# One fused pass for edge scores, softmax and sums, with ScalarE weighing two tiles of every group and POOL two

## The chip, the cores and the metric

The kernel runs on 1 core of one Trainium2 chip. The time is the device time of one execution in microseconds. A core has five engines with a queue each: TensorE (PE, its weight loads are PEld), VectorE (DVE), ScalarE (ACT), GpSimd (POOL), and SyncE (SP), which here only issues transfers. They run side by side and wait for each other by semaphores.

## The reference

One layer over 6250 nodes and 100000 edges, sorted by target: a graph attention part, a linear attention ("mixer") part, and a feed-forward part with eight experts.

```python
edge_index = jnp.stack([src, dst])
xn = _layernorm(x, axis=-1)
x = x + gnn(xn, edge_index, edge_type_64, ...) + mix(xn[None], Wqkv, Wout, bout)[0]
x = x + ffn(_layernorm(x, axis=-1)[None], ...)[0]

# gnn: H = 4 heads of D = 64
Q, K, V = (enh @ W + b for W, b in ...)        # (6250, 4, 64) each
mod_k = K[src] + 0.2 * rel_w[edge_relations][:, None, :]
scores = jnp.einsum('ehd,ehd->eh', Q[dst], mod_k) / D ** 0.5
seg_max = jax.ops.segment_max(scores, dst, num_segments=N)
ex = jnp.exp(scores - seg_max[dst])
denom = jax.ops.segment_sum(ex, dst, num_segments=N)
agg = jax.ops.segment_sum((ex / denom[dst])[:, :, None] * V[src], dst, num_segments=N)
out = where(deg > 0, agg, V) @ Wo + bo         # then a layer norm with the residual
# mix: per head, dots = k^T v over all nodes (k, v normed), out = q @ dots / n, then Wout
```

## The kernel before, in words

The nodes stand in blocks of 128 rows; 49 of them hold real nodes. Everything is float32 except one-hot masks and the queries, which are kept as three bfloat16 parts that add up to the float32 value. The program runs stage after stage, with a barrier between two; inside a stage each engine has its own queue, written out by hand, and the loops are hardware loops over unrolled bodies.

- stage_project norms the nodes, multiplies them with Wq, Wk, Wv and stores key and value rows side by side (kv_d, 512 values a node). The queries stay in SBUF.
- stage_tiles cuts the sorted edges into tiles of 128, so that no tile crosses a node block: up to 832 tiles (104 rows of 8), each with its source nodes, its targets within the block and its relation types. It also makes a list of 440 items, pairs of neighbouring tiles of one block.
- stage_scores works groups of four tiles, over a ring of eight groups. POOL gathers the key and value rows of four tiles by four indirect transfers (L721). PE makes the relation part of the key (L858) and the query row of each edge (L867), by matmuls with one-hot weights. VectorE adds the relation to the key (L771), multiplies by the query (L776) and reduces over the 64 values of a head (L781); it also builds the one-hots from broadcast rows (L730, L732). ScalarE copies the scores away (L671), writes the gather's indices (L654) and issues the store of the value half of the rows to v_d (L662), because the ring slot is used again. POOL's next gather into the slot waits for that store (v_out). Beside this, once every four groups, one node block of the mixer: PE multiplies its rows with Wk and Wv of the mixer (L824), the engines norm them, and PE and VectorE add the block to the dots (L820, L738).
- stage_softmax turns all scores so that tiles lie along the free axis, finds the largest score of each target with scans forth and back (L1103, L1105) and a small chain over the 104 rows, takes exponentials and turns them back. Beside it, PE turns the dots into one matrix z (L983, L1045) and multiplies 24 of the 49 node blocks with it (L994; MIXED, quads 3 to 8).
- stage_aggregate loads the value rows of each item from v_d again, ScalarE and POOL multiply them by the exponentials (L1248, L1275; POOL has three of four tiles, in every fourth group two), VectorE builds float32 one-hots of the targets (L1309), PE sums (L1362) and VectorE adds the result to the block's row of sums (L1333), which lies in SBUF.
- stage_nodes divides by the denominators, multiplies with Wo, adds the mixer, norms, and runs the first feed-forward layer; it is planned by quads of four blocks. For the quads outside MIXED it makes the mixer product itself (L1780). stage_tail gathers nodes by expert and runs the second layer.

The loop of POOL in the score pass, whose waits set the order of the gathers:

```python
with pool.Fori(0, RTURNS) as i:
    for g in range(RING):
        pool.wait_ge(S["index_ready"], i * RING + g + 1)
        pool.wait_ge(v_out[g], i * 16)
        pool.wait_ge(S["key_added"], i * RING + g + 1)
        ...
        for b in range(GROUP):
            nc.gpsimd.indirect_dma_start(out=kv[:, g * GROUP + b, :], ...)
```

## Time and profile before

| what | value |
|---|---|
| time, median of 3 executions | 2430.98 us (2426.83 to 2432.63) |
| span of the profiled execution | 2688.0 us |
| PE busy | 2053.3 us (76%) |
| VectorE busy | 1812.8 us (67%) |
| POOL busy | 1455.5 us (54%) |
| ScalarE busy | 866.2 us (32%) |
| moved by DMA | 649.78 MB, mean 242 GB/s |

The profile is of one execution, and that one took 257 us longer than the median of the executions that were only timed. Busy time counts the instructions of an engine without register, branch, semaphore and DMA-issuing ones. The ends of matmuls are modelled. "remote" as the reason of a wait means a transfer whose issuer the profile does not name there; "issue" is time in which the engine waited for nothing that the profile shows. A group whose line says (+1 forms) mixes shapes in its mean.

### The profile page before, as it was taken

What the parts mean: (1) busy time and instruction counts of PE and PEld (TensorE: products, weight loads), DVE (VectorE), ACT (ScalarE), POOL (GpSimd) and SP (SyncE); (2) the same over time, 40 slices, a digit from 0 to 9 for tenths busy, and PEclk for the clock granted to TensorE, in tenths of its full rate; (3) what the DMA queues carried; (4) which work ended last, traced back from release to release, by engine and by line L of the source; (5) the groups of instructions that cost most, each with busy time, mean ns of one, the idle gap of its engine ahead of it and who ended that gap; (6) DMA issues with size and microseconds to landing.
All of it is one profiled execution on the core that took longest, in us unless ns stands there. A gap on an engine that the chain in (4) does not pass through costs nothing. (4 is left out here: it accounts for less than half of the span.)

```text
span 2688.0 us, 50400 instructions
## 1 busy us (share of the span) xinstructions
PE 2053.3 (76%) x11356; PEld 1424.0 (53%) x11357; DVE 1812.8 (67%) x3157; ACT 866.2 (32%) x2796; POOL 1455.5 (54%) x1358
## 2 busy tenths in 40 slices
PE   8945666666666666665666679999987999969997
PEld 4523443443443344343344457777775556558886
DVE  6864677777777777777777878788878787441121
ACT  4530111101101111111111267777763555542221
POOL 4646556666566566566566237777766444113432
PEclk9976777777777777777777889999999999989999
DMA  6648888888888888888889958888864463375441
GB/s 217 224 149 258 272 283 285 282 295 285 287 286 289 288 284 289 287 283 289 291 281 288 248 206 291 280 280 276 281 216 136 143 224 132 120 275 181 167 159 61
DMA packets 388110, 649.78 MB, mean 242 GB/s; under 512 B 40234, under 2 KB 235950, under 8 KB 387924
## 3 DMA queue, kind: packets, MB, share of 16 engines
q1 hardware_dynamic: 200132, 277.43, 31.4%
q0 software_dynamic: 77824, 262.55, 31.1%
q10 hardware_dynamic: 110096, 109.07, 11.6%
q8 instruction: 32, 0.52, 0.1%
q14 instruction: 26, 0.21, 0.0%
HBM read 471.00 MB, written 178.83 MB: 242 GB/s over the span
## 5 line engine op out<-in xcount | busy, mean ns | idle before, releaser
L721 POOL DMA_INDIRECT s_kv<-kv_d,s_index x832 | 792.6, 953 | 528.7 <-issue 230.3
L867 PE MATMUL s_q_ps<-q,s_is_dst 128*128 x2496 | 426.5, 319 | 240.8 <-issue 217.0
L867 PEld LDWEIGHTS s_q_ps<-q,s_is_dst 128*128 128x128 bf16 x2496 | 262.0, 110 | 350.8 <-issue 279.0
L1362 PE MATMUL a_sum_ps<-a_w,a_is_dst 128*128 128x260 f32 x1760 | 403.1, 387 | 20.6 <-DVE sums L1333 11.9
L771 DVE TENSOR_TENSOR s_key<-s_kv,s_rel_ps 128x1024 f32<-128x1024 f32 x208 | 252.6, 1214 | 241.3 <-remote 233.4
L1275 POOL TENSOR_TENSOR a_w<-a_v,a_w 128x512 f32<-128x512 f32 x220 | 299.3, 1366 | 165.9 <-ACT a_w L1232 107.1
L1362 PEld LDWEIGHTS a_sum_ps<-a_w,a_is_dst 128*128 128x128 f32 x1760 | 328.0, 191 | 95.7 <-issue 25.1
L776 DVE TENSOR_TENSOR s_key<-s_key,s_q_ps 128x1024 f32<-128x1024 f32 x208 | 253.9, 1221 | 95.5 <-remote 76.2
L671 ACT COPY scores<-s_part 128x32 f32 (+1 forms) x104 | 22.6, 218 | 864.0 <-DVE s_part L781 716.2
L1248 ACT ACTIVATE a_w<-a_v,a_w 128x64 f32<-128x64 f32 x1100 | 285.7, 335 | 3.6 <-DMA a_v<-v_d 3.6
L1309 DVE SCALAR_TENSOR_TENSOR a_is_dst<-node_of,first_node,a_col_ps 128x256 f32<-128x256 f32 x440 | 208.6, 475 | 82.7 <-PE a_sum_ps L1362 64.9
L781 DVE TENSOR_REDUCE s_part<-s_key 128x16 f32<-128x1024 f32 x208 | 253.7, 1220 | 10.7
L820 PE MATMUL s_mv_ps<-s_mixed 128*128 128x128 f32 x416 | 107.9, 441 | 184.4 <-issue 121.0
L2140 PE MATMUL e_y_ps<-wd,e_ht 128*128 x896 | 204.1, 382 | 10.7 <-ACT e_ht L2001 10.7
L820 PEld LDWEIGHTS s_mv_ps<-s_mixed 128*128 128x128 f32 x416 | 92.6, 327 | 211.0 <-issue 138.0
L858 PEld LDWEIGHTS s_rel_ps<-rel,s_is_kind 64*128 64x128 bf16 x2496 | 103.0, 103 | 167.7 <-issue 167.2
L1333 DVE TENSOR_TENSOR sums<-sums,a_sum_ps 128x260 f32 x440 | 183.2, 416 | 7.5 <-PE a_sum_ps L1362 6.9
L1795 PE MATMUL h_h_ps<-n_x2t,h_w 128*128 128x512 f32 (+1 forms) x416 | 187.2, 573 | 0.2 <-ACT h_ht L1559 0.2
L2140 PEld LDWEIGHTS e_y_ps<-wd,e_ht 128*128 128x128 f32 x896 | 166.7, 191 | 34.3 <-issue 13.7
L858 PE MATMUL s_rel_ps<-rel,s_is_kind 64*128 64x64 bf16 x2496 | 135.5, 203 | 54.3 <-issue 51.2
L2093 DVE TENSOR_TENSOR e_y<-e_y_ps,bd 128x256 f32<-128x256 f32 x56 | 23.6, 421 | 217.9 <-PE e_y_ps L2140 126.6
L1953 POOL DMA_INDIRECT e_xh<-xh_d,near x56 | 53.5, 955 | 139.4 <-DVE e_res L2097 101.3
(308 smaller groups left out, 2879.8 us busy)
## 6 DMA issues: line engine op xcount, KB each, us to landing
a_v<-v_d SPq DMA_DIRECT2D x440, 256.0 KB, 3.7
v_d<-s_kv ACTq DMA_DIRECT2D x208, 512.0 KB
s_local<-local_d SPq DMA_DIRECT2D x106, 256.0 KB
xh_d<-h_hid SPq DMA_DIRECT2D x24, 1024.0 KB, 7.5
s_kind<-type_d SPq DMA_DIRECT2D x212, 64.0 KB
s_kv<-kv_d,s_index POOLq DMA_INDIRECT x832
kv_d<-pkv SPq DMA_DIRECT2D x50, 256.0 KB, 2.0
wd<-in_L_ffn_Wd SPq DMA_DIRECT2D x8, 1024.0 KB, 11.9
```

What stands on the lines that cost most here:

```text
L721: nc.gpsimd.indirect_dma_start(out=kv[:, g * GROUP + b, :], out_offset=None, in_=R["kv"], in_offset=bass.IndirectOffsetOnAxis(ap=index[:, ...
L771: nc.vector.tensor_tensor(by_head(key[:, b]), by_head(kv[:, g * GROUP:(g + 1) * GROUP, 0:C]), rel_ps[b][:, 0:GROUP, None, :].broadcast_to( ...
L776: nc.vector.tensor_tensor(key[:, b], key[:, b], q_ps[b][:], ALU.mult).then_inc(S["qr_free"], 1)
L781: nc.vector.tensor_reduce(part[:, h, b * GROUP:(b + 1) * GROUP, :].rearrange("p u h -> p (u h)"), key[:, b].rearrange("p u (h d) -> p (u h ...
L820: ins = nc.tensor.matmul(mv_ps[:, pair], mvs[:, pair], mks[:, pair], start=True, stop=True)
L858: ins = nc.tensor.matmul(rel_ps[b][:, u, :], is_kind[half, h, u * P:(u + 1) * P], M["rel3"][half, j, :], start=(j == 0), stop=(j == 2))
L867: ins = nc.tensor.matmul(q_ps[b][:, u, :], is_dst[:, h, e], M["q3"][:, bass.ds(regs[g % GROUPS * GROUP + u], 1), j, :] .rearrange("p a c - ...
L1248: ins = nc.scalar.activation(w[:, g % WRING, u, at], v[:, g, u, at], ACT.Copy, scale=w[:, g % WRING, u, C + hd:C + hd + 1])
L1275: nc.gpsimd.tensor_tensor(heads(w[:, at, mine, 0:C]), heads(v[:, g, mine, :]), w[:, at, mine, C:, None].broadcast_to([P, len(tiles), H, D] ...
L1309: nc.vector.scalar_tensor_tensor(out=is_dst[:, g % WRING, 2 * k:2 * k + 2, :], in0=node_of[:, bass.ds(tile[j], 2)][:, :, None].broadcast_t ...
L1362: ins = nc.tensor.matmul(sum_ps[(g * PAIRS + k) % BANKS][:], is_dst[:, g % WRING, 2 * k + u, :], w[:, g % WRING, 2 * k + u, :], start=(u = ...
L2140: ins = nc.tensor.matmul(y_ps[n % 2][:, b, :], ht[:, n % 2, c, b * P:(b + 1) * P], wd[:, bass.ds(regs[b], 1), c, :].rearrange("p a n -> p ...
```

## The change

stage_scores, stage_softmax and stage_aggregate are replaced by one stage, stage_edges, and a small one, stage_join.

stage_tiles now gives every block an even number of tiles, 880 in all (110 rows of 8), so that a pair of tiles always lies in one block; the list of items goes. It writes masks for the scans (769 values a tile) and the first and last target of each tile to DRAM.

stage_edges works 220 groups of four tiles over a ring of ten groups. A step s of the program handles group s: its keys, queries and scores as before, but key, product and the gathered rows stay in the ring slot. Four groups make a chunk (55 chunks). At the first step of the next chunk the 64 rows of scores (4 heads by 16 tiles) are turned, scanned forth and back, and the tiles' ends are linked by a chain of tiny operations that carries the running maximum over from chunk to chunk (VectorE, then POOL, then PE). One step later VectorE subtracts the maximum, ScalarE takes exponentials, PE turns them back, and ScalarE writes them into the ring slots beside the values. Then ScalarE multiplies the values of two tiles of the group and POOL of two, in place; PE sums with float32 one-hots, and VectorE adds to the block's sums, multiplied by 0 or 1 (keep) and, where a target crosses a chunk, rescaled first. Sums trail scores by six steps. One mixer block goes along with each of the first 50 chunks; of it POOL now does two small operations and the scaling of the keys, and ScalarE squares. There is one PSUM bank for the sums, where there were four. The sums lie in the space of queries that are no longer needed.

stage_join makes z from the dots. MIXED becomes empty, so stage_nodes makes the mixer product of all 49 blocks.

The core of the diff:

```diff
-TS_ROWS = 104
+TS_ROWS = 110
...
-MIXED = range(3, 9)
+MIXED = range(0, 0)
...
+        ACT_TILES = {g: range(0, 2) for g in range(BODY)}
+        POOL_TILES = {g: range(ACT_TILES[g].stop, GROUP) for g in range(BODY)}
...
+            def exponentials(s, i):
+                c = i * 5 + s // 4 - 1
+                since(act, "shifted", c + 1)
+                act.nop(nofuse=True)
+                nc.scalar.activation(score[:], score[:], ACT.Exp).then_inc(S["exp_done"], 1)
+                since(act, "scaled", c * 2)
+                nc.scalar.activation(factor[:], drop_ps, ACT.Exp, scale=M["straddle"][:, bass.ds(c, 1)]
+                                     ).then_inc(S["factor_ready"], 1)
+                since(act, "exp_turned", c + 1)
...
+            def gather(s, i):
+                g = s % RG
+                since(pool, "index_ready", i * BODY + s + 1)
+                since(pool, "summed", 2 * (i * BODY + s - RG) + 2)
...
+            def body(i, first, last):
+                for s in steps_of(last):
+                    if has(s, 3, first, last):
+                        gather(s + 3, i)
+                    if has(s, -5, first, last):
+                        weigh(s, i)
+                    if s % 4 == 0 and has(s, -1, first, last):
+                        chain(s, i)
+                    if s % 4 == 3 and mixing(s, 0, first, last):
...
+            def add(a, k, i):
+                n = (i * BODY + a) * 2 + k
+                since(dve, "summed", n + 1)
+                since(dve, "added", n)
...
+            def body(i, first, last):
+                for s in steps_of(last):
+                    live = lambda off: has(s, off, first, last)
+                    if s % 2 == 0 and live(0):
+                        add_key(s, i)
+                        add_key(s + 1, i)
+                    if live(-7):
+                        add(s - 7, 1, i)
+                    if s % 4 == 0 and live(-1):
+                        scans(s, i)
+                    if live(0):
+                        multiply(s, i)
+                    if s % 4 in (0, 1):
+                        mixer(s, i, first, last)
+                    if live(0):
+                        reduce(s, i)
+                    if s % 4 == 0 and live(-1):
+                        ends_step(s, i)
+                    if s % 4 == 1 and live(-2):
+                        shift(s, i)
+                    if live(-5):
+                        node_hot(s, i)
+                    if live(-6):
+                        if s % 4 == 2:
+                            fetch(s, i)
+                            rescale(s, i)
+                        add(s - 6, 0, i)
+                    if s % 2 == 1 and live(3):
+                        onehots(s, i)
+                    if s % 4 in (2, 3):
+                        mixer(s, i, first, last)
...
+            def aggregate(a, k, i):
+                n = i * BODY + a
+                if k == 0:
+                    since(pe, "act_done", n + 1)
+                    since(pe, "pool_done", n + 1)
+                    since(pe, "hot_done", n + 1)
+                since(pe, "added", 2 * n + k)
+                pe.nop(nofuse=True)
+                slots = tile_range(a)
+                for u in range(2):
+                    ins = nc.tensor.matmul(sum_ps[:, 0:AGG], hot[:, a % 2, 2 * k + u, :],
+                                           kv[:, slots.start + 2 * k + u, C - H:], start=(u == 0), stop=(u == 1))
+                ins.then_inc(S["summed"], 1)
```

Three places show how the order of instructions moves. First POOL's queue. Before, in the score pass, it holds nothing but gathers of four tiles each (L721; s_v_out is the landing of a slot's value store):

```order
L715 REGISTER_ALU [waits s_index_ready]
L718 REGISTER_ALU [waits s_key_added,s_v_out0]
L721 DMA s_kv<-kv_d,s_index 128x512 [waits s_qr_done]
L721 DMA s_kv<-kv_d,s_index 128x512 x3
L714 REGISTER_ALU
L721 DMA s_kv<-kv_d,s_index 128x512 [waits s_key_added,s_index_ready,s_v_out1]
L721 DMA s_kv<-kv_d,s_index 128x512 x3
L714 REGISTER_ALU
L718 REGISTER_ALU [waits s_key_added,s_v_out2,s_index_ready]
L721 DMA s_kv<-kv_d,s_index 128x512 [waits s_qr_done]
L721 DMA s_kv<-kv_d,s_index 128x512 x3
L721 DMA s_kv<-kv_d,s_index 128x512 [waits s_key_added,s_index_ready,s_v_out3]
```

Now, at the first step of a chunk, it holds gathers (L813), the weighing (L823), the chain (L833 to L841) and the mixer's scaling (L866):

```order
L813 DMA s_kv<-kv_d,s_index 128x512 [waits s_summed]
L813 DMA s_kv<-kv_d,s_index 128x512 x3
L647 ISA
L823 TENSOR_TENSOR s_kv<-s_kv 128x2x256 [waits s_ex_ready]
L647 REGISTER_ALU
L833 TENSOR_TENSOR s_carry<-s_run_f,s_record 1x64 [waits s_ends_run,s_chain_back]
L835 TENSOR_TENSOR s_carry<-s_run_b,s_record 1x64
L836 TENSOR_TENSOR s_drop<-s_run_f,s_run_b 1x4
L838 COPY s_ends<-s_run_f 1x4
L839 ISA
L841 TENSOR_SCALAR s_drop<-s_drop,s_record 1x4 [waits s_chained]
L866 TENSOR_TENSOR s_mixed<-s_mixed,s_rkv 128x512 [waits s_rkv_ready]
```

The weighing came over from the sum stage, the chain and the scaling from VectorE; the gathers wait for sums (s_summed) where they waited for a store.

Second VectorE's queue. Before, a group of the score pass is three wide operations (L771, L776, L781), here with the add to the dots ahead and the one-hots behind:

```order
L738 TENSOR_TENSOR dots<-dots,s_mv_ps 128x512 [waits s_dots_done]
L771 TENSOR_TENSOR s_key<-s_kv,s_rel_ps 128x1024 [waits s_reduced,s_gathered3,s_rel_done]
L774 REGISTER_ALU
L776 TENSOR_TENSOR s_key<-s_key,s_q_ps 128x1024 [waits s_qr_done,s_key_added]
L780 REGISTER_ALU [waits s_part_used]
L781 TENSOR_REDUCE s_part<-s_key 128x16 [waits s_qr_free]
L730 TENSOR_SCALAR s_is_dst<-s_local,lane 128x1024 [waits s_rows_in1]
L732 TENSOR_SCALAR s_is_kind<-s_kind,lane 128x512
```

Now, from the end of a chunk's first step on (L980 adds into the sums, L904 multiplies, L1013 adds to the dots, L912 reduces, L947 and L951 shift):

```order
L980 ISA [waits s_summed,s_added]
L980 SCALAR_TENSOR_TENSOR q<-q,keep,s_sum_ps 128x260
L647 REGISTER_ALU
L980 ISA [waits s_summed,s_added]
L980 SCALAR_TENSOR_TENSOR q<-q,keep,s_sum_ps 128x260
L647 REGISTER_ALU
L904 TENSOR_TENSOR s_kv<-s_kv,s_q_ps 128x4x256 [waits s_key_added,s_q_done]
L1013 TENSOR_TENSOR dots<-dots,s_mix_ps 128x512 [waits s_dots_added,s_dots_done]
L912 TENSOR_REDUCE s_part<-s_kv 128x4x4 [waits s_mul_done,s_scores_turned]
L947 SCALAR_TENSOR_TENSOR s_most<-s_mask,s_turn_ps,s_most 64x128 [waits s_chain_back,s_exp_turned]
L949 ISA
L951 SCALAR_TENSOR_TENSOR s_most<-s_mask,s_turn_ps,s_most 64x128 [waits s_joined]
```

The adds into the sums and the shift came in between the wide operations; the two adds that stand side by side each wait for the one ahead and for PE.

Third PE's queue around the dots. Before, they are followed by the relation part and the queries of the next group:

```order
L820 MATMUL s_mv_ps<-s_mixed 128x128 [waits s_mvs_ready,s_mks_ready]
L820 MATMUL s_mv_ps<-s_mixed 128x128 x3
L853 REGISTER_ALU
L858 MATMUL s_rel_ps<-rel,s_is_kind 128x64 [waits s_key_added]
L858 MATMUL s_rel_ps<-rel,s_is_kind 128x64 x11
L862 REGISTER_ALU
L867 ISA [waits s_qr_free]
L867 MATMUL s_q_ps<-q,s_is_dst 128x256
```

Now, at the change from a chunk's first step to its second (L1199 dots, L1126 queries, L1142 sums):

```order
L1199 MATMUL s_mix_ps<-s_mixed 128x128 [waits s_mv_read]
L1199 MATMUL s_mix_ps<-s_mixed 128x128 x3
L647 REGISTER_ALU [waits s_onehot_ready]
L1126 ISA [waits s_mul_done]
L1126 MATMUL s_q_ps<-q,s_is_dst 128x256
L1126 ISA
L1126 MATMUL s_q_ps<-q,s_is_dst 128x256
L1126 ISA
L1126 MATMUL s_q_ps<-q,s_is_dst 128x256 x4
L647 REGISTER_ALU
L647 REGISTER_ALU [waits s_hot_done,s_pool_done,s_act_done]
L1142 MATMUL s_sum_ps<-s_kv,s_hot 128x260 [waits s_added]
```

Behind this sum follow the transposes that bring the chain's result to VectorE (L1166, L1167), so that these now stand behind the dots, which wait for POOL's scaling (s_mks_ready, just ahead of the rows). On ScalarE the first exponential of a chunk has a table load ahead of it that waits for the shift, and the square root of the mixer has another.

## Rows read from the trace of the kernel before

**Rows 1.** stages: length, busy PE, PEld, DVE, ACT, POOL, clock, DMA, GB/s

```profile
196.00:1530.00 1334.00, 844.34 (x5828) 534.97 (x5828) 970.80 (x1146) 153.00 (x512) 792.48 (x832) 0.75 0.89 282
1530.00:1583.00 53.00, 39.14 (x190) 32.41 (x190) 44.46 (x59) 33.87 (x43) 2.81 (x4) 0.87 0.50 174
1583.00:2004.00 421.00, 403.13 (x1760) 327.99 (x1760) 332.43 (x880) 326.75 (x1538) 299.28 (x220) 0.99 0.83 274
2050.00:2395.00 345.00, 328.12 (x1543) 197.20 (x1544) 232.94 (x458) 190.79 (x340) 118.41 (x54) 0.97 0.47 164
```

**Rows 2.** waits of POOL in the score pass: us in total, times, longest

```profile
POOL s_kv L721 <- issue: 230.3, 714, 1.7
POOL s_kv L721 <- remote: 215.1, 80, 2.9
POOL s_kv L721 <- PE s_q_ps L867: 65.4, 21, 5.8
```

**Rows 3.** timeline of POOL in the score pass: start, length, operation, idle before

```profile
613.92 0.94 POOL L721 DMA_INDIRECT s_kv<-kv_d,s_index  x1 [2.75 <-PE s_q_ps L867]
...
622.69 0.95 POOL L721 DMA_INDIRECT s_kv<-kv_d,s_index  x1 [0.30 <-issue]
626.36 0.95 POOL L721 DMA_INDIRECT s_kv<-kv_d,s_index  x1 [2.72 <-remote]
```

**Rows 4.** VectorE instructions by line: busy us, mean ns of one, idle before

```profile
L776 DVE TENSOR_TENSOR s_key<-s_key,s_q_ps 128x1024 f32<-128x1024 f32 x208 | 253.9, 1221 | 95.5 <-remote 76.2 <-PE s_q_ps L867 13.1
L781 DVE TENSOR_REDUCE s_part<-s_key 128x16 f32<-128x1024 f32 x208 | 253.7, 1220 | 10.7
L771 DVE TENSOR_TENSOR s_key<-s_kv,s_rel_ps 128x1024 f32<-128x1024 f32 x208 | 252.6, 1214 | 241.3 <-remote 233.4 <-PE s_rel_ps L858 4.3 <-issue 3.5
...
L1333 DVE TENSOR_TENSOR sums<-sums,a_sum_ps 128x260 f32 x440 | 183.2, 416 | 7.5 <-PE a_sum_ps L1362 6.9 <-DVE sums L1333 0.4 <-issue 0.2
...
L730 DVE TENSOR_SCALAR s_is_dst<-s_local,lane 128x1024 bf16<-128x1024 bf16 x105 | 51.3, 489 | 6.7 <-DMA s_kind<-type_d 6.7
L732 DVE TENSOR_SCALAR s_is_kind<-s_kind,lane 128x512 bf16<-128x512 bf16 x105 | 38.0, 362 | 0.0
...
L738 DVE TENSOR_TENSOR dots<-dots,s_mv_ps 128x512 f32<-128x512 f32 x52 | 35.2, 677 | 0.4 <-remote 0.4
...
L1103 DVE TENSOR_TENSOR_SCAN m_most<-m_new,m_score 104x1024 f32<-104x1024 f32 x4 | 9.1, 2284 | 0.0
```

**Rows 5.** timeline of ScalarE in the softmax stage: z, the table load

```profile
1542.07 0.60 ACT L1045 ACTIVATE z<-x_z_ps 128x512 f32<-128x512 f32 x1
1542.68 1.28 ACT L1047 ACT_TABLE_LOAD   x1
1543.97 0.20 ACT L1047 ACTIVATE m_early<-ones 128x1 f32<-128x1 f32 x1
```

**Rows 6.** groups by line of PE (sums, mixer in nodes) and ScalarE (weighing)

```profile
L1362 PE MATMUL a_sum_ps<-a_w,a_is_dst 128*128 128x260 f32 x1760 | 403.1, 387 | 20.6 <-DVE sums L1333 11.9 <-ACT a_w L1248 8.8
...
L1248 ACT ACTIVATE a_w<-a_v,a_w 128x64 f32<-128x64 f32 x1100 | 285.7, 335 | 3.6 <-DMA a_v<-v_d 3.6
...
L1780 PE MATMUL n_swap_ps<-z,n_xnt 128*128 128x256 f32 x100 | 22.7, 379 | 0.0
```

**Rows 7.** POOL instructions by line, shapes apart

```profile
L1275 POOL TENSOR_TENSOR a_w<-a_v,a_w 128x512 f32<-128x512 f32 x55 | 57.4, 1044 | 88.5 <-DMA a_v<-v_d 53.3 <-ACT a_w L1232 35.2
...
L424 POOL IOTA t_number<- 104x8 f32 x1 | 0.1, 138 | 1.2 <-POOLq L69 1.2
```

**Rows 8.** timeline of PE in the score pass

```profile
616.62 2.08 PE L820 MATMUL s_mv_ps<-s_mixed 128*128 128x128 f32 x8 [2.82 <-DVE s_mixed L756]
618.63 0.82 PE L858 MATMUL s_rel_ps<-rel,s_is_kind 64*128 64x64 bf16 x12
619.38 1.78 PE L867 MATMUL s_q_ps<-q,s_is_dst 128*128 x12
620.99 1.88 PE L824 MATMUL s_mk_ps<-wmix,s_xnt 128*128 128x512 f32 x4
```

More of the change, by code:

```diff
@@ new lines, in body @@
+            def body(i, first, last):
+                for s in steps_of(last):
+                    if has(s, 4, first, last):
+                        indices(s + 4, i, first)
+                    if s % 4 == 1 and has(s, -2, first, last):
+                        exponentials(s, i)
+                    if has(s, -5, first, last):
+                        weigh(s, i)
+                    mixer(s, i, first, last)
+            for g in range(4):
+                indices(g, 0, True)
+            turns(act, body)
@@ new lines, in _, with before, looped @@
+            st.mark(nc.vector.tensor_copy(at(LN, CHUNK_T)[:, :, 0:CHUNK_T - 1], tall(link[:, 1:], CHUNK_T - 1)))
+            st.settle()
+            nc.vector.memset(both[:, 0:1], 0.0).then_inc(S["records_ready"], 1)
+            def before():
+                held["blk"] = [dve.snap(r, min_val=0, max_val=RBLK - 1) for r in blk_at]
+            def looped(i, first, last):
+                if not first:
+                    before()
+                body(i, first, last)
+            turns(dve, looped)
@@ new lines, in _, with looped @@
+            relations(0, 0, 0)
+            queries(0, 0, 0, GROUP)
+            relations(0, 0, 1)
+            pe.wait_ge(S["straddle_in"], 1)
+            nc.tensor.matmul(turn_ps[:, 0:NCHUNK], M["ones"][0:1, :], first_row[:], start=True, stop=True).then_inc(S["straddle_in"], 1)
+            def looped(i, first, last):
+                if not first:
+                    held["blk"] = [pe.snap(r, min_val=0, max_val=RBLK - 1) for r in at_block]
+                body(i, first, last)
+            turns(pe, looped)
```

1257 lines of the change are left out of this document (576 added, 681 removed).

## The prediction

> **What bounds the kernel now.** I read the busy table by stage first. Three stages go away in the change: the score pass (1334 us), the softmax stage (53 us) and the sum stage (421 us), together 1808 us of the span of 2688.0 us [rows 1]. The rest of the span is 880 us. In the score pass no engine is near full (DVE 970.80 us of 1334, PE 844.34, POOL 792.48), but the DMA engines stand at 0.89 [rows 1]. So I read next what POOL waits for there: 280 us on "remote" and on PE, in 101 waits [rows 2]. The timeline shows where: eight gathers, the last starting 8.77 us behind the first, so a spacing of 1.25 us, then one gap of about 2.7 us [rows 3]. 832 gathers are 104 such sets of eight, so 104 x 2.7 = 281 us. POOL waits there for a ring slot whose V half is still on its way out to v_d. The sum stage is bound by PE, 403.13 us of 421 [rows 1].
>
> **Span and median.** The span is 257 us longer than the median of 2430.98 us. The score pass is the only long stage that stands on transfers, and its ring waits (281 us) are about as large as that difference. I therefore take it that in the executions that are timed the ring waits are nearly gone, and the pass runs at POOL's issue rate: 832 x 1.25 = 1040 us, with start and end about 1077. That is worked out, not seen. It sets the true price of the three stages: 1808 - 257 = 1551 us. The changed kernel loads the DMA engines much less (no V stores and reloads), so its span and its median should lie close together, and I forecast both with one sum.
>
> **Part 1, the rest.** 880 us stay. The tile stage gets masks: three 1024-wide and one 3080-wide VectorE operations, about 6 us by 1.214 us per 1024 [rows 4], and a store of 1.36 MB, about 5 us at 282 GB/s [rows 1]; with a latency I take 12. The new small stage that builds z from the dots cost 12.7 us in the softmax stage (1530 to the end of the z copy, 1542.67 [rows 1, 5]), where other work lay beside it; now nothing does: 13. The node stage, in which PE is busy 328.12 of 345 us [rows 1], takes back the mixer products of 24 blocks; 25 blocks cost 22.7 us today [rows 6], so +22. Filling the new pass: about 16 gathers before the first group has landed, 20 us; draining: five groups at some 3.4 us, 17 us. Sum: 880 + 12 + 13 + 22 + 37 = **964 us**.
>
> **Part 2, one chunk of the fused pass.** It works 220 groups of four tiles (880 tiles instead of 832), in 55 chunks of four groups; 50 of these also carry one mixer block. Each engine's sum per chunk:
> - POOL: 16 gathers x 1.25 = 20.0 [rows 3]; four weighings of 512 elements x 1.044 = 4.2 [rows 7]; the five small operations of the chain, each between 0.14 (8 elements) and 0.24 (64, from the two rows of [rows 7]), with their own wait 1.1; the mixer's rr, vkv and the 512-wide scaling 1.5; waits and no-ops about 1. **28**.
> - VectorE: add, multiply, reduce, 4 x (1.214 + 1.221 + 1.220) = 14.6 [rows 4]; eight adds into the sums 3.3 (L1333); four one-hots of 512 by L738, 2.7; two edge one-hot pairs 1.7; four short scans (2284 ns for 1024, so 0.3 to 0.4 each) 1.3; three shifts, the rescale and a copy 1.6; the mixer's two half reduces, add and reciprocal 2.1; one register load 0.6. **27.9**.
> - PE: queries 4 x 1.78, relations 4 x 0.82, mixer 2.08 + 2 x 1.88 [rows 8]; sums 403.1/880 = 0.46 per tile, 7.3 [rows 6]; transposes about 1.5. **25**, at the granted clock of 0.75 that the pass has now [rows 1]; somewhat less if it rises.
> - ScalarE: 32 weighings x 0.26 (285.7/1100) = 8.3 [rows 6]; two table loads 2.6 [rows 5]; mixer, indices and exponentials about 4. **15**.
>
> Two engines are thus full at 28 us and a third at 25, and they are coupled in order. I walked one chunk (steps A to D, one group each, time 0 at A) through the order of the engines. VectorE alone: A 8.0, B 6.2, C 8.3, D 5.4. Now the waits. There is one PSUM bank for the sums, so between two adds lie the matmuls of the next half (two tiles at 0.46, 0.92): 1.1 us at the end of A, where the next operation is that add, and 0.5 at the end of C. At the end of D the first half of the group stands behind 2 us of mixer matmuls on PE: 1.0. In A the chain: ends_run at 6.9, POOL's five operations to 8.2, its scaling to 9.3, PE's dots to 11.4, half of the queries and a sum to 13, and only then the chain's transposes, about 13.5; VectorE wants them at 12.7 for the shift: 0.3 to 1.2. Then shift, table load 1.28 [rows 5], exponentials, transpose back, copy: weights are ready at about 16.5, ScalarE has weighed at 18.7, PE sums at 21, and the add comes at 23, so this part hides. 27.9 + 1.1 + 0.5 + 1.0 + 0.7 = 31.2; POOL, which waits about 2 us for the weights of the chunk's first group, comes to 30.2. I take **31 us**, and 28 without a mixer block: 50 x 31 + 5 x 28 = 1690 us. What is unsure lies between 28 (all waits hidden) and some 35 (the chain's tail surfaces in every chunk).
>
> **A rule against the change.** After the table load in the softmax stage the next activation starts 0.01 us behind it [rows 5], so I charge 1.28 us for each. The Trainium skill, ScalarE: Activation LUTs, "What ACT_TABLE_LOAD costs", counts a drain of about 1380 ns beside the 1283 ns, 2.66 us for every switch. The trace does not show that drain. By the page, each exponential would come 1.4 us later, and if none of it hid, the forecast would be some 70 us higher.
>
> **Sum.** 964 + 1690 = 2654, say **2655 us**, 9% above the median of before, although it is 1% under the span of before. The reason is that three stages, of which the first ran at POOL's issue rate and hid VectorE's work, are replaced by one in which POOL has 8 us per chunk more to do than gathering.
>
> **Rivals.**
> 1. *The fullest engine alone sets the pace*: 28 us per chunk, 26 without a mixer: 964 + 1400 + 130 = 2494 us, still slower by 3%. For it: most products are ordered one or two steps ahead of their use. Against it: the single sum bank and three engines above 80%.
> 2. *The chain surfaces*: if the weights of a chunk's first group come late, PE's sums, ring slots and POOL's next gathers, which wait for them, all move. At 35 us (31 without): 964 + 1750 + 155 = 2869 us. For it: POOL's gather for step s+3 waits for sums that are only one step old.
> 3. *Faster, because the gather is cheaper off the profile*: if the 0.30 us behind each gather [rows 3] belongs to the recording, POOL's sum falls by 4.8 to 23, and the score pass of before was held by VectorE (970.80 us busy [rows 1]; the groups that I added up for it come to about 1010, so neighbours overlap by some 4%, an estimate). With that overlap VectorE's 27.9 are 26.8, and if the mixer's part overlaps too the chunk takes 26: 964 + 1300 + 120 = 2384, about 2400. The point from which it decides is (2430.98 - 964)/55 = 26.7 us per chunk. The same time comes out if the 257 us were spread evenly: 2654 x 2430.98/2688.0 = 2400. Against both: the ring waits alone already explain the difference.
>
> **Chances.** Forecast (29.5 to 33 us per chunk, 2570 to 2760) 0.50; rival 1, 0.13; rival 2, 0.25; rival 3, 0.12, of which 0.02 fall near no change. A measurement of this kernel tells about 0.3% from no change. Faster 0.10, same 0.03, slower 0.87. The range runs from rival 1 to rival 2, 2480 to 2850; what is left out is most of rival 3 and the worst of rival 2.
>
> **What the profile will show.** Right, if the fused pass takes about 1700 us, POOL and VectorE are both busy or issuing for about nine tenths of it, the DMA rate there falls from 282 to about 170 GB/s (1.05 MB of gathers and some 0.25 MB of indices' rows and masks per step of 7.75 us), the span lies near the median, and VectorE's waits name s_sum_ps and the chain's transposes. POOL's gather spacing of 1.25 with a weighing behind every fourth tests POOL's sum. Wrong, if a chunk takes under 26.7 us (the waits I charged are hidden and the engine sums too large), or if the span again lies far above the median, since then the 257 us were not the ring's waits. The node stage should be longer by about 22 us and the tile stage by about 12.

## The result: 15% slower, 150 us beyond the forecast

The changed kernel takes 2804.54 us (median of 4 executions, 2797.92 to 2816.24) against 2430.78 us for the kernel before: ratio 1.1542, 95% interval 1.1513 to 1.1571. The direction was forecast and the range of 2480 to 2850 us holds the time; the point, 2655 us, is 150 us too low, and even the likeliest case's own range, 2570 to 2760, misses it.

The head of the page of the changed kernel, with the row of granted clock by slices (line numbers here are those of the changed kernel):

```profile
span 2814.4 us, 48153 instructions
...
PE 2213.6 (79%) x11982; PEld 1502.4 (53%) x11983; DVE 1874.7 (67%) x3373; ACT 1097.2 (39%) x3216; POOL 1613.6 (57%) x1829
...
PEclk9967888887788888878887888888868999989998
```

Span and median agree within 0.4%, where they were 257 us apart before. ScalarE's share rose to 39%, the DMA engines fell to a mean of 157 GB/s.

Busy time by stretch: the fused pass, stage_join, the nodes (columns as in [rows 1]):

```profile
207.00:2093.00 1886.00, 1414.15 (x8282) 948.07 (x8282) 1416.82 (x2309) 732.25 (x2505) 1251.22 (x1525) 0.82 0.55 153
2093.00:2108.00 15.00, 7.25 (x24) 5.48 (x24) 0.00 (x0) 1.61 (x2) 1.31 (x3) 0.70 0.60 193
2108.00:2530.00 422.00, 384.63 (x1802) 244.21 (x1802) 262.46 (x532) 210.88 (x386) 151.79 (x68) 0.96 0.47 157
```

The three stages of [rows 1] took 1808 us; the fused pass takes 1886. Nodes with routing take 422 us where 399 stood before, and the pass starts some 12 us later than the score pass did. No engine is near full in the pass: PE 75%, VectorE 75%, POOL 66%. DMA is at 153 GB/s instead of the forecast 170.

What the engines wait for there (us in total, times, longest; 250 to 2050 us, 53.8 chunks at 33.47 us):

```profile
PE s_sum_ps L1142 <- DVE q L980: 228.9, 192, 3.9
DVE q L980 <- PE s_sum_ps L1142: 210.8, 212, 2.5
POOL s_kv L823 <- ACT s_kv L757: 206.9, 52, 4.9
...
PE s_turn_ps L1174 <- ACT s_factor L749: 130.5, 54, 2.6
...
DVE dots L1013 <- PE s_mix_ps L1199: 82.7, 44, 5.8
...
DVE s_most L947 <- PE s_turn_ps L1167: 66.9, 51, 1.9
...
POOL s_kv L813 <- PE s_sum_ps L1142: 60.3, 51, 1.4
...
PE s_mix_ps L1199 <- POOL s_mixed L866: 49.4, 47, 4.7
...
DVE s_kv L896 <- issue: 23.9, 8, 3.3
```

These answer to [rows 2] and to the idle columns of [rows 4]. VectorE waits for PE's sums (L980) and for the chain's transposes (L947), which were named ahead, and for the dots (L1013), which were not. PE waits as long for VectorE's adds: the two engines hold each other up, and neither waits for a gather.

One piece of PE's timeline, from the end of a chunk's last step over its successor's first (start, length, operation, idle before), to be set against [rows 8]:

```profile
1025.50 1.12 PE L1142 MATMUL s_sum_ps<-s_kv,s_hot 128*128 128x260 f32 x4 [2.03 <-DVE q L980]
...
1026.74 1.46 PE L1126 MATMUL s_q_ps<-q,s_is_dst 128*128 x6
...
1030.36 2.07 PE L1142 MATMUL s_sum_ps<-s_kv,s_hot 128*128 128x260 f32 x4 [1.41 <-DVE q L980]
...
1033.37 2.05 PE L1199 MATMUL s_mix_ps<-s_mixed 128*128 128x128 f32 x8 [0.20 <-POOL s_mixed L866]
1035.21 1.49 PE L1126 MATMUL s_q_ps<-q,s_is_dst 128*128 x6
1036.49 1.29 PE L1142 MATMUL s_sum_ps<-s_kv,s_hot 128*128 128x260 f32 x4
```

PE's lines of the pass (busy us, mean ns of one; idle before), to be set against [rows 6]:

```profile
L1142 PE MATMUL s_sum_ps<-s_kv,s_hot 128*128 128x260 f32 x1760 | 586.8, 464 | 242.2 <-DVE q L980 241.6
L1126 PE MATMUL s_q_ps<-q,s_is_dst 128*128 x2640 | 421.4, 304 | 0.8 <-issue 0.6
L1177 PE MATMUL s_mix_ps<-wmix,s_xnt 128*128 128x512 f32 x400 | 237.6, 725 | 0.0
...
L1199 PE MATMUL s_mix_ps<-s_mixed 128*128 128x128 f32 x400 | 97.0, 419 | 49.4 <-POOL s_mixed L866 49.4
```

A tile's sum costs 586.8/880 = 0.67 us here; in the sum stage of before it was 0.46. The granted clock in the stretch of the timeline, the last but two column of each row (1.00 is 2.4 GHz, 0.50 is 1.2 GHz):

```profile
1022.00:1024.00 2.00, 1.47 (x11) 0.96 (x9) 2.00 (x4) 1.64 (x3) 1.89 (x3) 1.00 0.70 141
1024.00:1026.00 2.00, 0.50 (x2) 0.49 (x3) 1.90 (x4) 1.55 (x8) 1.19 (x3) 1.00 0.86 258
1026.00:1028.00 2.00, 2.00 (x11) 1.00 (x9) 1.98 (x4) 0.85 (x5) 1.39 (x3) 0.69 0.80 250
...
1030.00:1032.00 2.00, 1.64 (x4) 1.17 (x4) 0.21 (x1) 0.00 (x0) 1.82 (x6) 0.50 0.71 217
...
1036.00:1038.00 2.00, 2.00 (x12) 1.41 (x10) 1.28 (x2) 0.00 (x0) 1.69 (x2) 0.75 0.66 182
1038.00:1040.00 2.00, 0.93 (x8) 0.58 (x7) 1.48 (x4) 0.42 (x1) 0.20 (x1) 1.00 0.74 213
```

The same four matmuls of a sum take 1.12 us at 1025.5 and 2.07 us at 1030.4. PE has stood 2.03 us for an add in between 1023 and 1025.5, the clock falls to 1.2 GHz around 1027, and it stays there, over a second wait of 1.41, until about 1037. In that stretch, of one chunk, lies what the shift is waiting for: second sum, dots (2.05), half of the queries (1.49) and most of a sum; the transposes follow at 1037.7, when the clock is rising again. VectorE shows the other side (its waits of 2.47, 1.17 and 1.03 us end with these very matmuls):

```profile
1032.68 0.48 DVE L980 SCALAR_TENSOR_TENSOR q<-q,keep,s_sum_ps 128x260 f32 x1 [2.47 <-PE s_sum_ps L1142]
...
1035.46 0.69 DVE L1013 TENSOR_TENSOR dots<-dots,s_mix_ps 128x512 f32<-128x512 f32 x1 [1.17 <-PE s_mix_ps L1199]
...
1038.31 0.35 DVE L947 SCALAR_TENSOR_TENSOR s_most<-s_mask,s_turn_ps,s_most 64x128 f32<-64x128 f32 x1 [1.03 <-PE s_turn_ps L1167]
```

### The profile page after: what moved, and what is told of

The parts are those of the page before. It is cut to its first block and busy times, and to the rows that moved or that the text cites. A ratio compares the mean times of both kernels' runs of the same rounds, so it can differ in the third digit from the quotient of the medians.

```text
span 2814.4 us, 48153 instructions
## 1 busy us (share of the span) xinstructions
PE 2213.6 (79%) x11982; PEld 1502.4 (53%) x11983; DVE 1874.7 (67%) x3373; ACT 1097.2 (39%) x3216; POOL 1613.6 (57%) x1829
## 5 line engine op out<-in xcount | busy, mean ns | idle before, releaser
L813 POOL DMA_INDIRECT s_kv<-kv_d,s_index x880 | 883.0, 1003 | 371.8 <-issue 256.9
L1142 PE MATMUL s_sum_ps<-s_kv,s_hot 128*128 128x260 f32 x1760 | 586.8, 464 | 242.2 <-DVE q L980 241.6
L1142 PEld LDWEIGHTS s_sum_ps<-s_kv,s_hot 128*128 128x128 f32 x1760 | 356.6, 225 | 340.3 <-issue 289.3
L769 ACT ACTIVATE s_kv<-s_kv 128x64 f32<-128x64 f32 x1760 | 441.6, 337 | 5.1
L1126 PE MATMUL s_q_ps<-q,s_is_dst 128*128 x2640 | 421.4, 304 | 0.8 <-issue 0.6
L980 DVE SCALAR_TENSOR_TENSOR q<-q,keep,s_sum_ps 128x260 f32 x440 | 211.4, 480 | 241.6 <-PE s_sum_ps L1142 234.5
L823 POOL TENSOR_TENSOR s_kv<-s_kv 128x512 f32<-128x512 f32 x220 | 231.8, 1055 | 217.4 <-ACT s_kv L757 214.7
L1126 PEld LDWEIGHTS s_q_ps<-q,s_is_dst 128*128 128x128 bf16 x2640 | 276.0, 108 | 146.1 <-issue 74.5
L747 ACT ACT_TABLE_LOAD x50 | 64.2, 1283 | 642.6 <-DVE s_score L955 642.6
L912 DVE TENSOR_REDUCE s_part<-s_kv 128x16 f32<-128x1024 f32 x220 | 268.3, 1220 | 16.8
L896 DVE TENSOR_TENSOR s_kv<-s_kv,s_rel_ps 128x1024 f32<-128x1024 f32 x220 | 257.8, 1212 | 25.0 <-issue 24.4
L904 DVE TENSOR_TENSOR s_kv<-s_kv,s_q_ps 128x1024 f32<-128x1024 f32 x220 | 265.4, 1207 | 0.8
L1177 PE MATMUL s_mix_ps<-wmix,s_xnt 128*128 128x512 f32 x400 | 237.6, 725 | 0.0
L988 DVE TENSOR_TENSOR s_hot<-col,place 128x512 f32<-128x512 f32 x220 | 149.6, 680 | 0.0
L1199 PE MATMUL s_mix_ps<-s_mixed 128*128 128x128 f32 x400 | 97.0, 419 | 49.4 <-POOL s_mixed L866 49.4
```

The costliest lines, as they stand in the source:

```text
L769: ins = nc.scalar.activation(at, at, ACT.Copy, scale=kv[:, slots.start + u, C - H + hd:C - H + hd + 1])
L813: nc.gpsimd.indirect_dma_start(out=kv[:, g * GROUP + b, :], out_offset=None, in_=R["kv"], in_offset=bass.IndirectOffsetOnAxis(ap=index[:, ...
L823: nc.gpsimd.tensor_tensor(by_head(kv[:, mine, C:]), by_head(kv[:, mine, C:]), kv[:, mine, C - H:C, None].broadcast_to([P, len(tiles), H, D ...
L896: nc.vector.tensor_tensor(by_head(mine), by_head(mine), rel, ALU.add).then_inc(S["key_added"], 1)
L904: nc.vector.tensor_tensor(mine, mine, q_ps[s % 2][:], ALU.mult).then_inc(S["mul_done"], 1)
L912: nc.vector.tensor_reduce(part[:].rearrange("p h t -> p t h")[:, t0:t0 + GROUP, :], by_head(kv[:, tile_range(s), 0:C]), AX_X, ALU.add).the ...
```

## Experiments

The median is given for each run, and the difference from the changed kernel, 2804.54 us. Line numbers are those of the run itself and can differ by a few from the changed kernel's. The mean time of a chunk is taken from the first and the last of the 55 shifts; it is 33.47 us in the changed kernel (256.9 to 2064.4).

### Was the score pass of before held by stores only in the traced execution?

```diff
-                act.dma_start(R["v"][...], kv[:, g * GROUP:(g + 1) * GROUP, C:]).then_inc(v_out[g], 16)
+                if not more:
+                    act.dma_start(R["v"][...], kv[:, g * GROUP:(g + 1) * GROUP, C:]).then_inc(v_out[g], 16)
...
-                    pool.wait_ge(v_out[g], i * 16)
...
-   sp.dma_start(v[:, g, 2 * k:2 * k + 2, :], R["v"][:, bass.ds(regs[in_set(g, k)], 2), :])
+   sp.dma_start(v[:, g, 2 * k:2 * k + 2, :], R["v"][:, T - 2:T, :])
```

> The kernel before without the stores of the value half in the score pass (all but those of the last turn; the sum stage then loads the same bytes from one tile pair, so its sums are those of wrong values). POOL's gather then waits for no store. The prediction held that the ring waits are in the profiled execution only and that the timed pass runs at POOL's 1.25 us per gather: median 2400 to 2431 us, and a span that falls from 2688 to 2400 to 2460 us. Rival: the store's wait is in the timed executions too: the median falls by up to 281 us, towards 2150 us. Second rival: recording stretches all gathers: the span stays 200 us or more above the median.

Median 2427.93 us, ratio to before 0.9985 (0.9976 to 0.9995); span 2425.8 us. The median moved by 4 us, the span by 262. Its gathers run from 196.8 to 1242.3 us, 1.258 us apart, and POOL's wait for "remote" [rows 2] is gone:

```profile
POOL s_kv L721 <- issue: 224.1, 735, 0.3
...
POOL s_kv L721 <- DVE s_key L771: 23.5, 77, 0.3
```

So the prediction's first assumption holds: in the timed executions the stores held nobody, and the three stages were worth 1551 us, not 1808. The kernel before, with its stores, agrees: its 34 executions beside the experiments have spans of 2424.1 to 2435.3 us. So it was one traced execution that took 2688 us; whether recording the trace did that, or the execution itself, no run shows. Without this step the forecast of 2655 us would have been held against the span of 2688, as a gain.

### Is the pace a loop through POOL and the exponentials?

The loop would be this: POOL's weighing waits for the exponentials, POOL's next chain stands behind that weighing in its queue, and the next shift and exponentials wait for the chain. If nothing else came later, this circle would set the time of a chunk. Two runs test it. The first loads the table for Exp while ScalarE waits anyway:

```diff
                     nc.scalar.activation(skv[:], vkv[:], ACT.Sqrt).then_inc(S["skv_ready"], 1)
+                    nc.scalar.activation(early[:], M["ident"][:, 0:1], ACT.Exp)
```

> One small exponential is added on ScalarE right behind the mixer's square root, so that the table for Exp is loaded while ScalarE waits for the shift anyway; the number of loads stays. The prediction let the load hide (no change, 2804 us within 0.5%). Rival, a closed loop through POOL, the chain and the exponentials (POOL's weighing waits for the weights, its next chain waits for POOL): the load lies on that loop in 50 chunks, 50 x 1.28 = 64 us less, about 2740 us. If a drain of 1.38 us came with each load, 50 x 2.66 = 133 us less, about 2670 us.

2850.86 us: **46 us slower**, chunk 33.95. All three expectations miss. PE's wait ahead of the turn back (L1174, the transpose of the exponentials) fell from 130 to 66 us, as it should, but VectorE became slower at its work: 1415.71 us for 2200 instructions in the window, where it had 1375.30 for 2229. The timeline shows one of VectorE's one-hots (L889) that starts with POOL's weighing (L825):

```profile
1015.23 1.04 POOL L825 TENSOR_TENSOR s_kv<-s_kv 128x512 f32<-128x512 f32 x1 [3.25 <-ACT s_kv L758]
1015.24 1.17 DVE L889 TENSOR_SCALAR s_is_kind<-s_kind,lane 128x512 bf16<-128x512 bf16 x1
```

The one-hot of 512 takes 1.17 us where it takes 0.35 otherwise; it ends just behind the weighing. By lines, this one-hot has a mean of 488 ns (first fence) instead of 346 in the changed kernel (second); with the 1024 wide ones, the float32 ones and the longest scan of the chain it comes to some 62 us more in the window, and the waits that went down don't pay for that:

```profile
L889 DVE TENSOR_SCALAR s_is_kind<-s_kind,lane 128x512 bf16<-128x512 bf16 x106 | 51.7, 488 | 0.0
```

```profile
L887 DVE TENSOR_SCALAR s_is_kind<-s_kind,lane 128x512 bf16<-128x512 bf16 x106 | 36.7, 346 | 0.0
```

The early weights moved POOL's weighing onto VectorE's one-hots. The Trainium skill, SBUF — State Buffer, "SBUF: two separate sides", says that VectorE and GpSimd share one pair of ports under an exclusive lock, so that whoever comes second waits for the whole instruction of the other; for VectorE it says so of operations in a two-port mode, or with two inputs from SBUF while GpSimd reads SBUF. The rows agree: the one-hot takes 1.17 us against 0.35 and ends 0.14 us behind a weighing of 1.04 that started 0.01 us ahead of it.

The second gives all weighing to ScalarE, where the change has two tiles on ScalarE and two on POOL:

```diff
-        ACT_TILES = {g: range(0, 2) for g in range(BODY)}
+        ACT_TILES = {g: range(0, 4) for g in range(BODY)}
...
-                    if has(s, -5, first, last):
-                        weigh(s, i)          # POOL
...
-                    since(pe, "pool_done", n + 1)
```

> ScalarE weighs all four tiles of a group and POOL none. The prediction had VectorE's 31 us per chunk as the pace, with POOL at 30.2 just beside it: POOL's relief is worth 0 to 1 us per chunk, 2750 to 2804 us. The closed loop has POOL waiting 4 us per chunk for the weights ahead of its gathers, and weighing 4.2 us more; without both the loop opens and VectorE is next at 28 to 31 us per chunk: 3 to 4 us less in 50 chunks, 2600 to 2650 us. If ScalarE, with 8 us more per chunk, comes late for PE's sums: slower than 2804 us.

2806.74 us (2777.95 to 2820.24), ratio 1.1501 (1.1417 to 1.1585): no change. The loop through POOL, which I had read from POOL's waits for the weights of some 4 us, does not set the pace of this kernel: POOL now waits 387 us for PE's sums instead of 60, and the chunk stays at 33.1. ScalarE, with twice the weighing, is not late for PE either, which waits 11 us for it (250 to 1900 us). VectorE waits less for dots and shift (95 us for 150) and more for sums (263 for 211); the mean clock is 0.80 for 0.83, and PE's busy time rises from 1361 to 1408 us:

```profile
POOL s_kv L813 <- PE s_sum_ps L1139: 387.0, 128, 6.6
...
DVE q L978 <- PE s_sum_ps L1139: 263.1, 237, 2.9
```

```profile
250.00:2050.00 1800.00, 1408.16 (x8065) 937.88 (x8065) 1379.25 (x2246) 1130.17 (x4185) 1006.00 (x1273) 0.80 0.54 155
```

### Do the dots stand in the chain's way?

```diff
-                if s % 4 == 0 and mixing(s, -4, first, last and s > 0):   # PE, dots at the end of the step
+            def dots(s, i, first, last):
+                if s % 4 == 1 and mixing(s, -5, first, last and s > 1):
...
                         turn_chain(s, i)
+                    dots(s, i, first, last)
...
                         shift(s, i)                                       # VectorE
+                    if s % 4 == 1:
+                        mixer(s, i, first, last)
```

> The mixer's dots on PE stand behind the chain's transposes instead of ahead of them, and VectorE's add to the dots behind the shift. The prediction charged 0.3 to 1.2 us per chunk to the chain behind the dots: 15 to 60 us less, 2745 to 2790 us. The closed loop has the whole of the dots (2.0 us) in series with POOL's work and the chain: 50 x 2.0 = 100 us less, about 2705 us. If VectorE's own waits for the single bank of sums set the pace instead, no change within 1%.

2702.57 us, ratio 1.1142 (1.1105 to 1.1179): **102 us less**, chunk 31.41. VectorE's wait for the dots is gone and that for the shift fell from 67 to 38 us. The size is what the closed loop gave, but the run above speaks against that loop as the pace. The chain itself (POOL's scaling, dots, queries, sum, transposes) is what VectorE waits for, and the dots were 2 us of it. The mean clock rose as well, from 0.83 to 0.88 (250 to 1900 us); how the two share the gain was not measured apart.

All three edits at once:

> The three edits together. If they are prices on one closed loop, they don't add: once POOL is out of the loop, VectorE's 27.9 us of work and its waits for the single bank of sums remain, 28 to 31 us per chunk, 2500 to 2650 us. If each took its own wait away: 2804 - 64 - 100 - 170 = about 2470 us. By the prediction's own walk: 2690 to 2790 us.

2686.99 us, ratio 1.1057 (1.1038 to 1.1075), chunk 31.13: 16 us below the dots alone, 3 us under what the prediction's walk gives and above the two other figures. The prices don't add. With no weighing on POOL, the one-hots that had grown with the early exponential are short again: their means over the whole kernel are 345, 480 and 680 ns, where that run had 483, 603 and 743.

### Does the single bank of sums set the pace?

```diff
-                    if live(-7):
+                    if s % 2 == 0 and live(-7):
                         add(s - 7, 1, i)
...
                         multiply(s, i)
+                    if s % 2 == 1 and live(-7):
+                        add(s - 7, 1, i)
```

> In the odd steps VectorE's second add into the sums stands behind the multiply instead of right behind the first add, so that PE has the multiply's 1.2 us for its matmuls into the single bank. The prediction charged 1.1 + 0.5 us per chunk to these two places: 55 x 1.6 = 88 us less, about 2715 us. If VectorE and PE only hand the wait on (PE's sums come later, and with them the chain's transposes behind them), 0 to 40 us less, 2765 to 2804 us. If these places carry all of the 211 us that VectorE waits for sums, about 2610 us.

2800.69 us, ratio 1.1518 (1.1495 to 1.1540): nothing. The wait went from one line to another, sums 211 to 166 us, dots 83 to 133:

```profile
DVE q L980 <- PE s_sum_ps L1144: 165.6, 161, 2.4
DVE dots L1013 <- PE s_mix_ps L1201: 132.6, 50, 4.8
```

> The kernel with all three edits (2687 us) with the add moved as in the run above, and on PE the chain's transposes ahead of the first sum of their step. There VectorE waits for PE's sums 226 us in the 1800 us window, 1.5 and 0.9 us at the two places per chunk. Theory: VectorE and PE pace each other over the one bank of sums; the two places go and the shift no longer stands behind a sum: 50 x 2.4 = 120 us less, about 2565 us. Rival: PE at its lower clock is what comes late, and the wait moves to the next add: 2650 to 2690 us.

2694.20 us, ratio 1.1068 (1.1008 to 1.1128): the same as without the two moves, near the rival's range. A wait that is shortened is handed on as long as something else sets the pace.

### Is it PE's clock?

Matmuls whose results nobody reads fill the places where PE stood:

```diff
+            def fill(n, name, value):
+                since(pe, name, value)
+                for _ in range(n):
+                    nc.tensor.matmul(mix_ps[:], M["wmix"][:, 0, 0:P], M["wmix"][:, 0, 0:MI], start=True, stop=True)
...
+                    if filled:                      # s % 4 == 0
+                        fill(2, "mv_read", read)
                     if live(-6):
                         aggregate(s - 6, 0, i)
...
+                            fill(2, "dots_added", i * 5 + s // 4)
                         turn_back(s, i)
+                    if filled:
+                        fill(1, "mv_read", read)
                     if live(-6):
                         aggregate(s - 6, 1, i)
```

> The changed kernel with matmuls on PE whose results nobody reads (128x512, into the mixer's bank while it is free), two ahead of the first sum and one ahead of the second sum of a chunk's first step, two ahead of the turn back. In these places PE stood 2.0, 1.4 and 2.5 us, and behind them its granted clock fell to 0.50: the second sum took 2.07 us instead of 1.11, the dots 2.05, queries 1.49 instead of 0.82, the sum ahead of the chain's transposes 1.3 to 1.9, the sum behind the turn back 2.10. Theory: these half-clock stretches lie on the chain from sums to shift, 3 to 4 us of every chunk; with PE kept busy the clock stays at 1.00 and the time falls by 50 x 2.8 to 50 x 3.8 us, to 2615 to 2665 us. Rival: the slow matmuls lie beside other waits, or the added ones delay PE by as much: 2780 to 2860 us.

2699.63 us, ratio 1.1109 (1.1077 to 1.1140): **105 us less, with 256 us of useless matmuls added on PE** (its busy time over the whole kernel grows by 10 us, since the other matmuls got shorter). The chunk is 31.28. The pass by window, and the dots with the sum behind them, at the same place as above:

```profile
207.00:2000.00 1793.00, 1437.80 (x8821) 913.51 (x8822) 1420.91 (x2317) 734.22 (x2503) 1255.49 (x1532) 0.95 0.59 165
```

```profile
1011.00 1.13 PE L1204 MATMUL s_mix_ps<-s_mixed 128*128 128x128 f32 x8 [0.27 <-POOL s_mixed L866]
...
1012.62 1.04 PE L1142 MATMUL s_sum_ps<-s_kv,s_hot 128*128 128x260 f32 x4
```

The mean clock is 0.95 for 0.82, the dots take 1.13 us for 2.05. VectorE waits 21 us for the shift where it waited 67. It is less than the expected 140 to 190 us; PE now waits longer for POOL's scaling ahead of the dots (67 us for 49).

> The same with the dots moved behind the chain's transposes (2703 us without the added matmuls), one matmul ahead of the turn back instead of two. By the clock theory the sums at the change from first to second step run at full clock: about 1 us for each of two sums and 0.6 us of queries per chunk, 50 x 1.5 to 2.5: 2580 to 2630 us. By the rival 2690 to 2760 us.

2724.97 us (2699.57 to 2730.96), ratio 1.1169 (1.1110 to 1.1227): no gain over the dots moved alone, although the clock rose from 0.88 to 0.93. Here the 1024 wide one-hots and the longest scan of the chain have become slower (means of 691 and 726 ns; 535 and 492 with the dots moved alone), some 29 us in the window of 250 to 2050 us; one of the one-hots, 1.01 us long, starts at 1007.53 beside a weighing of POOL from 1007.20.

> The same on the kernel with all three edits (2687 us; clock 0.896 over the span). Clock theory: 2560 to 2620 us. Rival: 2680 to 2740 us.

2631.33 us, ratio 1.0815 (1.0794 to 1.0836), chunk 30.05: 56 us below the same without added matmuls. POOL weighs nothing in this one, and the one-hots and the scan keep their short times (344, 480, 680 and 267 ns). It is also 94 us below the run above, which lacks the early exponential and has POOL weigh two tiles; 48 us of that is VectorE's busy time over the whole kernel (1916.5 us there, 1868.2 here). So with the clock held up, these two edits pay, which brought no gain in the changed kernel.

### How far does it go?

On the last kernel I moved the add as above, put the chain's transposes ahead of their step's first sum, and the dots into the gap ahead of the turn back in place of the matmul that filled it; VectorE's add to the dots moved behind its first add into the sums. PE's part:

```diff
+                    if s % 4 == 1 and live(-2):
+                        turn_chain(s, i)
                     if live(-6):
                         aggregate(s - 6, 0, i)
...
                         queries(s + 1, i, 2, GROUP)
...
+                    dots(s, i, first, last)
                     if s % 4 == 1 and live(-2):
                         turn_back(s, i)
```

> ScalarE weighs all tiles, the early exponential, matmuls nobody reads ahead of the two sums of a chunk's first step, the adds into the sums moved behind the multiply in odd steps, the chain's transposes ahead of the sum, and the dots on PE in the gap ahead of the turn back (their add behind the first add into the sums). With the clock held, VectorE's waits in a chunk of 29.35 us are 1.51, 0.93 and 0.33 us, all for the single bank. Theory: while PE ran at half clock the moved add only handed its wait on; at full clock it is hidden now, 50 x 2.4 us below the 2631 us: about 2510 us. Rival: the exchange of sums and adds sets the pace at any clock and the wait moves again: 2590 to 2640 us. Either way it stays above the kernel before, since VectorE's 26.4 us of work per chunk is near the break-even of 26.7.

2591.15 us, ratio 1.0644 (1.0626 to 1.0662), chunk 29.36: 40 us less, at the rival's figure. It is the best of these kernels and still 6% behind the kernel before. Then the split again, three tiles on ScalarE and one on POOL:

> The same with ScalarE weighing three tiles and POOL one. PE's sums waited 70 us for ScalarE's weighings when ScalarE had all four; a tile on POOL makes the weights ready 1 us earlier, but puts POOL's queue behind the exponentials again. By the run with all weighings on ScalarE (no change) neither side is the pace: within 20 us of the run above. If ScalarE's lateness is what is left: 40 to 60 us less. If POOL's wait in its queue is: 40 us more.

2711.00 us, ratio 1.1146 (1.1108 to 1.1184): **120 us slower for one tile in four on POOL**, three times the most that I expected. The float32 one-hots take 759 ns for 682, the narrow ones 478 for 409, and the mean clock falls from 0.95 to 0.91:

```profile
L990 DVE TENSOR_TENSOR s_hot<-col,place 128x512 f32<-128x512 f32 x220 | 166.9, 759 | 2.5 <-issue 2.5
```

That is about 31 us more in the three one-hot lines, and VectorE's busy time as a whole grew by 51 us (1861.3 to 1912.8). The rest I put down to PE, which waits 265 us for VectorE's adds where it waited 178 (250 to 1900 us); at one such place it stood 2.55 us, and the sum behind took 2.07 us again. How the two share the 120 us was not measured apart.

## Why the prediction was right, and where it was not

**Ring waits and median: right.** 262 us were in the one traced execution alone; the forecast said 257.

**The rest, 964 us: right.** Tiles +12 (forecast 12, in which the masks' 6 us are 7.3 by the price named with them), join 15 (13), nodes +23 (22), and the ends of the pass as forecast to some 10 us: 1886 less 54 x 33.47 leaves 79 us, the forecast's 1690 + 37 = 1727 less 54 x 30.7 leaves 69.

**The chunk: the step that failed.** The miss is one term: 33.47 us instead of a mean of 30.7, times 54, is 150 us. "27.9 + 1.1 + 0.5 + 1.0 + 0.7 = 31.2" was wrong in both halves, in opposite directions:

| per chunk, us | forecast | measured (window total / 53.8) |
|---|---|---|
| VectorE at work | 27.9, with a register load of 0.6 | 25.6 busy |
| waits for sums | 1.1 + 0.5 + 1.0 | 3.9 (210.8) |
| wait for the transposes | 0.7 | 1.2 (66.9) |
| wait for the dots | none | 1.5 (82.7) |
| change of a loop turn | none | 0.4 (23.9) |

The rest of the 33.47 us are small gaps. VectorE's work was overcharged by some 2 us, and its waits undercharged by 4.5. Of the work, no row gives the 0.6 us of the register load, and the timeline of the changed kernel has no gap where it stands (L988 ends at 1046.90, L968 starts at 1046.82).

For the sums, the step is the sentence "the matmuls of the next half (two tiles at 0.46, 0.92)". That price came from the sum stage, where PE ran at a clock of 0.99 [rows 1]; I used it in a pass for which I wrote myself that the clock is 0.75. A mean clock can be charged to an engine's sum, and PE's 25 us were near what it took. In a walk along a chain it can't: the two levels are not spread evenly. In the timeline above the clock falls behind a wait of PE, and the wait is where PE and VectorE hand over, so that the sum at the next hand-over ran at half speed. With the waits filled the kernel is 105 us faster, of 150 that were missed; that these are the same microseconds is an inference.

**The chain behind the dots: named, but put too early.** The wait for the transposes came out at the upper end of "0.3 to 1.2". What the walk left out is that VectorE waits for the dots themselves, and the price of the dots is not the reason: the walk had them at 2.08 us, and they took 2.05. They start late, by POOL's queue. Here it is beside VectorE's last scan of the chain:

```profile
1028.90 0.34 DVE L938 TENSOR_TENSOR_SCAN s_run_f<-s_record,s_ends 1x68 f32<-1x68 f32 x1
```

```profile
1028.91 0.94 POOL L813 DMA_INDIRECT s_kv<-kv_d,s_index  x1 [0.30 <-issue]
1029.86 1.06 POOL L823 TENSOR_TENSOR s_kv<-s_kv 128x512 f32<-128x512 f32 x1
1030.86 0.30 POOL L833 TENSOR_TENSOR s_carry<-s_run_f,s_record 1x64 f32<-1x64 f32 x1
...
1031.90 0.31 POOL L841 TENSOR_SCALAR s_drop<-s_drop,s_record 1x4 f32<-1x4 f32 x1 [0.18 <-POOL s_ends L838]
1032.20 1.03 POOL L866 TENSOR_TENSOR s_mixed<-s_mixed,s_rkv 128x512 f32<-128x512 f32 x1
```

A gather and a weighing stand ahead of the chain's five operations, which start 1.6 us behind the end of the scan that they need. Counted from the chunk's first add of keys (1022.61), the scan ends at 6.6 us, as forecast (6.9), but the five operations end at 9.6 instead of 8.2, the scaling at 10.6 instead of 9.3, the dots at 12.8 instead of 11.4, and the transposes start at 15.1 instead of 13.5 (medians of 49 chunks: 6.6, 9.6, 10.6, 12.8 and 15.7). The run with the dots moved gains 102 us, 2 us per chunk. Without POOL's weighing VectorE's waits for dots and transposes fell too, but the time stayed, so what POOL's place in the queue is worth by itself is not shown.

**"So this part hides": right for the time.** With the table load out of the way PE waits half as long ahead of the turn back, and the kernel is no faster. The drain that the Trainium skill (ScalarE: Activation LUTs, "What ACT_TABLE_LOAD costs") counts beside the 1283 ns is not in this trace either: the 99 loads of the pass have a mean of 1283 ns, and the exponential starts 0.01 us behind one. With the Trainium skill's figure the forecast, 70 us higher, would have been nearer to the time, for a reason that isn't there.

```profile
1039.58 1.28 ACT L747 ACT_TABLE_LOAD   x1 [12.72 <-DVE s_score L955]
1040.87 0.31 ACT L747 ACTIVATE s_score<-s_score 64x128 f32<-64x128 f32 x1
```

**POOL.** I gave it 30.2 us and thought it as full as VectorE. It works 22.6 us of 33.5 (1213.81/53.8), to which 4.6 us of gaps behind gathers come (247.9/53.8), so its sum of 28 was near; and taking its weighing away changes nothing in the changed kernel. "POOL and VectorE both busy or issuing for about nine tenths" was wrong: with its 248 us of issue gaps POOL comes to 81%, VectorE to 76%.

**The rivals.** The fullest engine did not set the pace (rival 1, 2494 us). Rival 2, the chain surfacing at 35 us per chunk, 2869 us, came nearer to the time than the forecast, 64 us against 150; its mechanism was half right: the chain does surface, but not through ring slots and POOL's gathers: neither VectorE nor PE waits for a gather, and the run without POOL's weighing is no faster. Rival 3 is excluded by the run without stores: the gathers stay 1.258 us apart where span and median agree.

**Open.** Whether a second bank for the sums would end the exchange was not tried. And the 29.4 us of the best chunk still hold 25.1 us of VectorE work (1369.33 of 1600 us), so the break-even of 26.7 us leaves some 1.6 us for all waits.

## What to carry to other kernels

Price a wait between two engines with the durations that hold at that place, not with a mean: here PE's clock fell behind its own waits, matmuls at a hand-over ran at half speed, and a few of no use ahead of them paid. In a walk through several queues, look at what stands ahead of each operation in its own queue. When a shortened wait turns up on the next line, something else sets the pace; undo candidates one at a time, try them again once the pace has moved, and believe the run, not the longest wait. And where two stages are joined into one, ask first which of them had hidden whose work: here the gathers had hidden VectorE's score work, and after the change every engine waits for another.

## What was not expected of the hardware

- PE's clock moves between its two levels within one chunk: in the chunk shown it falls to 0.50 behind a wait of 2.03 us and stays there for some 10 us, in which the matmuls of a sum take 2.07 us instead of 1.12. Added matmuls made a kernel 105 us faster.
- VectorE's instructions of 0.35 to 0.68 us can become 1.2 us and more beside a POOL instruction: a bf16 one-hot went from 0.35 to 1.17. The early exponential, which moves POOL's weighing by about a microsecond, cost more than the wait it removed.
- One traced execution of the kernel before spent about 260 us more in the score pass than the others, and no more elsewhere; with the stores gone, span and median agree within 2.2 us. Why is not shown.
